# Weighting the experts of a top-2 mixture: from VectorE alone to VectorE, ScalarE and GpSimd

### What does this kernel compute?

```
logits = u @ router_w + router_b                # 8 per token
w      = two largest of softmax(logits), divided by their sum; the other six are 0
out    = x + sum over e of w[:, e] * (u @ expert_w[e] + expert_b[e])
```

### What was edited?

VectorE now takes experts 0 to 3 of each tile. ScalarE multiplies experts 4 to 7 by their weights with one activation each, from PSUM into a tile glate in SBUF (two of them, used in turn). GpSimd adds the four scaled tiles in two additions, and then adds the sum to VectorE's output tile. TensorE waits for both VectorE and ScalarE before it fills a ps_e buffer again. The transposes of the next chunk's weights stand between tiles 1 and 2, and the residual matmuls of the next chunk follow tile 3. ScalarE fetches the next chunk after its first tile. The loops are written out, chunk by chunk. Removed lines are those of the listing above and are left out here.

```diff
@@ -2034,6 +2034,7 @@
 def expert_ffn(nc, xt, cm, wf, u, out):
 
     E, J, T = 8, CH // P, N // P
+    EV = 4
     with ExitStack() as ctx:
         p = Place(nc, ctx)
         lg = p.sb("lg", [P, T, E])
@@ -2115,6 +2116,8 @@
             wts = [p2.sb(f"gwt{s}", [E, CH]) for s in range(2)]
             xr = [p2.sb(f"gxr{s}", [P, J, P]) for s in range(2)]
             o = [p2.sb(f"go{s}", [P, J, P]) for s in range(2)]
+            late = [p2.sb(f"glate{s}", [P, E - EV, P]) for s in range(2)]
+            part = p2.sb("gpart", [P, 2, P])
             ps_e = [p2.ps(f"ps_e{s}", [P, 2, CH]) for s in range(2)]
             ps_w = p2.ps("ps_w", [E, CH])
             ps_r = [p2.ps(f"ps_r{s}", [P, J, P]) for s in range(2)]
@@ -2125,91 +2128,148 @@
             r_copied = p2.sem("gr_copied")
             e_mul = p2.sem("ge_mul")
             e_used = p2.sem("ge_used")
+            e_scaled = p2.sem("ge_scaled")
             step = p2.sem("g_step")
+            late_step = p2.sem("g_late_step")
+            o_ready = p2.sem("go_ready")
             o_stored = [p2.sem(f"go_stored{s}") for s in range(2)]
...
+
+            def expert(x, e):
+                return ps_e[x % 2][:, e // 4, e % 4 * P:(e % 4 + 1) * P]
+
             with nc.Block() as block:
                 @block.tensor
                 def _(pe):
...
+                    def turn_weights(t):
+                        pe.wait_ge(fixed, 3 * t + 3)
+                        if t:
+                            pe.wait_ge(w_copied, t)
+                        for j in range(J):
+                            mm = pe.transpose(ps_w[:, j * P:(j + 1) * P], w1[t % 2][:, j, :], cm("ident"))
+                        mm.then_inc(w_mul, 1)
+
+                    def residual(t):
+                        pe.wait_ge(w_copied, t + 1)
+                        if t >= 2:
+                            pe.wait_ge(r_copied, t - 1)
+                        for j in range(J):
+                            some = slice(j * P, (j + 1) * P)
+                            pe.matmul(ps_r[t % 2][:, j, :], xf[t % 2][:, some], cm("ident"), start=True, stop=False)
+                            mm = pe.matmul(ps_r[t % 2][:, j, :], wts[t % 2][:, some], wf("expert_b", 0, P)[0:E, :],
+                                           start=False, stop=True)
+                        mm.then_inc(r_mul, 1)
+
+                    def experts(t, j):
+                        x = t * J + j
+                        if x >= 2:
+                            pe.wait_ge(e_used, x - 1)
+                            pe.wait_ge(e_scaled, x - 1)
+                        for h in (1, 0):
+                            mm = pe.matmul(ps_e[x % 2][:, h, :], uf[t % 2][:, j * P:(j + 1) * P],
+                                           wf("expert_w", h * CH, CH), start=True, stop=True)
+                        mm.then_inc(e_mul, 1)
+
+                    turn_weights(0)
+                    residual(0)
+                    for t in range(NC):
+                        experts(t, 0)
+                        experts(t, 1)
+                        if t + 1 < NC:
+                            turn_weights(t + 1)
+                        experts(t, 2)
+                        experts(t, 3)
+                        if t + 1 < NC:
+                            residual(t + 1)
 
                 @block.scalar
                 def _(act):
...
+                    def fetch(t):
+                        if t >= 2:
+                            act.wait_ge(e_mul, (t - 1) * J)
+                            act.wait_ge(r_mul, t - 1)
+                            act.wait_ge(e_used, (t - 1) * J)
+                            act.wait_ge(e_scaled, (t - 1) * J)
+                        act.activation(uf[t % 2][:, :], u[:, t * CH:(t + 1) * CH], ACT.Copy).then_inc(fixed, 1)
+                        act.activation(xf[t % 2][:, :], xt[:, t * CH:(t + 1) * CH], ACT.Copy).then_inc(fixed, 1)
+                        act.activation(w1[t % 2][:, :, :], wt[:, t * J:(t + 1) * J, :], ACT.Copy).then_inc(fixed, 1)
+
+                    def copy_weights(t):
+                        act.wait_ge(w_mul, t + 1)
+                        if t >= 2:
+                            act.wait_ge(r_mul, t - 1)
+                        act.activation(wts[t % 2][:, :], ps_w[:, :], ACT.Copy).then_inc(w_copied, 1)
+
+                    def copy_residual(t):
+                        act.wait_ge(r_mul, t + 1)
+                        if t >= 2:
+                            act.wait_ge(e_used, (t - 1) * J)
+                        act.activation(xr[t % 2][:, :, :], ps_r[t % 2][:, :, :], ACT.Copy).then_inc(r_copied, 1)
+
+                    def scale(t, j):
+                        x = t * J + j
+                        act.wait_ge(fixed, 3 * t + 3)
+                        act.wait_ge(e_mul, x + 1)
+                        if x >= 2:
+                            act.wait_ge(o_ready, x - 1)
+                        for e in range(EV, E):
+                            ins = act.activation(late[x % 2][:, e - EV, :], expert(x, e), ACT.Copy, scale=w1[t % 2][:, j, e:e + 1])
+                        ins.then_inc(e_scaled, 1)
+
+                    fetch(0)
+                    copy_weights(0)
+                    copy_residual(0)
+                    for t in range(NC):
+                        scale(t, 0)
+                        if t + 1 < NC:
+                            fetch(t + 1)
+                        scale(t, 1)
+                        if t + 1 < NC:
+                            copy_weights(t + 1)
+                        scale(t, 2)
+                        scale(t, 3)
+                        if t + 1 < NC:
+                            copy_residual(t + 1)
 
                 @block.vector
                 def _(dve):
...
+                    for t in range(NC):
+                        dve.wait_ge(r_copied, t + 1)
+                        dve.wait_ge(fixed, 3 * t + 3)
+                        if t >= 2:
+                            dve.wait_ge(o_stored[t % 2], 16 * (t // 2))
+                        for j in range(J):
+                            x = t * J + j
+                            dve.wait_ge(e_mul, x + 1)
+                            link = Steps(dve, step, x * (EV - 1))
+                            for e in range(EV):
+                                ins = dve.scalar_tensor_tensor(o[t % 2][:, j, :], expert(x, e), w1[t % 2][:, j, e:e + 1],
+                                                               xr[t % 2][:, j, :] if e == 0 else o[t % 2][:, j, :],
+                                                               ALU.mult, ALU.add)
+                                if e < EV - 1:
+                                    link(ins)
+                            ins.then_inc(e_used, 1)
+
+                @block.gpsimd
+                def _(pool):
+                    for x in range(NC * J):
+                        t, j = x // J, x % J
+                        link = Steps(pool, late_step, x * 2)
+                        pool.wait_ge(e_scaled, x + 1)
+                        if x:
+                            pool.wait_ge(o_ready, x)
+                        link(pool.tensor_tensor(part[:, :, :], late[x % 2][:, 0:2, :], late[x % 2][:, 2:4, :], ALU.add))
+                        link(pool.tensor_tensor(part[:, 0, :], part[:, 0, :], part[:, 1, :], ALU.add))
+                        pool.wait_ge(e_used, x + 1)
+                        pool.tensor_tensor(o[t % 2][:, j, :], o[t % 2][:, j, :], part[:, 0, :], ALU.add).then_inc(o_ready, 1)
 
                 @block.sync
                 def _(sp):
...
+                    for t in range(NC):
+                        sp.wait_ge(o_ready, (t + 1) * J)
+                        sp.dma_start(out[t * CH:(t + 1) * CH, :].rearrange("(j p) c -> p j c", p=P),
+                                     o[t % 2][:, :, :]).then_inc(o_stored[t % 2], 16)
                     for s in range(2):
...
+                        sp.wait_ge(o_stored[s], 16 * (NC // 2))
```

More of the change, by code:

```diff
@@ L2127, in expert_ffn @@
             e_used = p2.sem("ge_used")
+            e_scaled = p2.sem("ge_scaled")
             step = p2.sem("g_step")
+            late_step = p2.sem("g_late_step")
+            o_ready = p2.sem("go_ready")
             o_stored = [p2.sem(f"go_stored{s}") for s in range(2)]
-            o_ready = p2.sem("go_ready")
+            def expert(x, e):
+                return ps_e[x % 2][:, e // 4, e % 4 * P:(e % 4 + 1) * P]
             with nc.Block() as block:
@@ L2133, in _ @@
                 def _(pe):
[L2134 to L2157, removed]
@@ L2159, in _ @@
+                    turn_weights(0)
[9 more added lines that the diff above has]
+                            residual(t + 1)
                 @block.scalar
                 def _(act):
-                    act.sem_inc(e_mul, FREE * J)
@@ L2178, in _ @@
                 @block.vector
                 def _(dve):
[L2180 to L2201, removed]
@@ L2211, in _ @@
                     for s in range(2):
```

(2 more changed lines are left out.)

### What did one profiled run look like?

How to read it: one execution, slowest core, us unless ns; L and a number is a source line. 1 busy time by engine, 2 the same in 40 slices (tenths; PEclk the granted TensorE clock), 3 DMA queues, 4 the chain that set the end, 5 groups by cost and what they waited for, 6 DMA issues and landing times. The chain is left out here.

```text
span 8617.8 us, 98199 instructions
## 1 busy us (share of the span) xinstructions
PE 7143.3 (83%) x27680; PEld 3578.7 (42%) x27680; DVE 6866.0 (80%) x8721; ACT 5208.8 (60%) x6486; POOL 3444.0 (40%) x1486
## 2 busy tenths in 40 slices
PE   6899988987999999996659999999776677777767
PEld 2333333333333333332428999998333232232243
DVE  6999999986999999995565665565588888888857
ACT  2555555553555555553334555554599999999931
POOL 2999999990999999991000000000000000000000
PEclk9999999998899999998879999999899999999979
DMA  1323333320333233330012333332000000000000
GB/s 68 106 103 106 103 106 109 106 89 18 109 107 105 103 109 108 104 105 5 0 55 49 53 53 51 53 53 60 23 1 1 1 1 1 1 1 1 1 3 17
DMA packets 223747, 483.97 MB, mean 56 GB/s; under 512 B 21784, under 2 KB 95768, under 8 KB 221600
## 3 DMA queue, kind: packets, MB, share of 16 engines
q1 hardware_dynamic: 223424, 480.13, 18.9%
HBM read 461.17 MB, written 18.87 MB: 56 GB/s over the span
## 5 line engine op out<-in xcount | busy, mean ns | idle before, releaser
L578 DVE TENSOR_TENSOR_SCAN h_b<-ps_da_b,state_b,dbx_b 128x512 f32<-128x512 f32 x2048 | 2481.4, 1265 | 20.7 <-PE ps_y_b L406 18.1
L614 POOL TENSOR_TENSOR h_b<-h_b,c_all_b 128x1024 f32<-128x1024 f32 x1024 | 2395.5, 2358 | 112.8 <-ACT state_b L476 111.9
L489 ACT ACTIVATE ps_da_b<-delta_b,neg_a_b 128x512 f32<-128x512 f32 x2048 | 1403.5, 690 | 1521.6 <-DVE h_b L578 1509.9
L406 PE MATMUL ps_y_b<-h_b,common_sb 128*128 128x512 f32 x4096 | 2120.4, 656 | 141.4 <-ACT y_b L481 131.6
L406 PEld LDWEIGHTS ps_y_b<-h_b,common_sb 128*128 128x128 f32 x4096 | 794.3, 206 | 1461.6 <-issue 1242.1
L1878 ACT ACTIVATE u_tok<-u_tok 128x4096 f32<-128x4096 f32 (+5 forms) x427 | 1300.9, 3118 | 15.1 <-DVE u_tok L1950 14.4
L1950 DVE TENSOR_SCALAR u_tok<-g_rep,f_bias 128x1024 f32<-128x1024 f32 (+7 forms) x1708 | 1009.6, 656 | 222.3 <-PE ps_s L1920 220.0
L1667 DVE TENSOR_TENSOR v_lo<-s_ps_v,v_hi 128x512 fp32r<-128x512 f32 x1024 | 693.0, 692 | 571.4 <-ACT v_hi L1638 568.7
L1920 PE MATMUL ps_s<-u_tok,w 128*32 128x512 f32 (+3 forms) x6152 | 698.7, 568 | 384.7 <-ACT u_tok L1878 384.1
L1638 ACT ACTIVATE v_hi<-s_ps_v 128x512 fp32r<-128x512 f32 x1024 | 613.7, 600 | 658.9 <-PE s_ps_v L1574 601.1
L602 POOL TENSOR_TENSOR dbx_b<-u_b,b_all_b 128x1024 f32<-128x1024 f32 x384 | 904.9, 2357 | 0.2
(11 more groups left out here) (330 smaller groups left out, 9081.7 us busy)
## 6 DMA issues: line engine op xcount, KB each, us to landing
c_all_b<-bc_rows SPq DMA_DIRECT2D x512, 512.0 KB, 3.6
b_all_b<-bc_rows SPq DMA_DIRECT2D x384, 256.0 KB, 3.4
phi_in<-phi_table SPq DMA_DIRECT2D x256, 256.0 KB, 4.8
spectrum<-x_spec SPq DMA_DIRECT2D x32, 256.0 KB, 4.6
spec_in<-spectrum SPq DMA_DIRECT2D x64, 128.0 KB, 2.7
xt<-in_x_cm_dram SPq DMA_DIRECT2D x4, 1024.0 KB, 7.9
x_spec<-in_m_plus_dram SPq DMA_DIRECT2D x4, 1024.0 KB, 7.2
x_spec<-in_m_minus_dram SPq DMA_DIRECT2D x4, 1024.0 KB, 10.2
```

The costliest lines, as they stand in the source:

```text
L406: pe.matmul(ps_y[:, half, :], cm("ident"), h[H_AT[n]][:, half, :], start=(n == 0), stop=(n == NS - 1)).then_inc(y_summed, 1)
L489: act.activation(da[half][:, :], delta[s][:, half, :], ACT.Exp, scale=neg_a[:, k, half, n:n + 1]).then_inc(da_ready, 1)
L578: dve.tensor_tensor_scan(h[r][:, half, order], da[half][:, order], dbx[n % NR][:, half, order], state[:, k % 2, half, n:n + 1], ALU.mult, ...
L614: pool.tensor_tensor(h[H_AT[n]][:, :, :], h[H_AT[n]][:, :, :], halves(c_all[n // NQ % NR][:, n % NQ, :], 2), ALU.mult).then_inc(hc_ready, 2)
```

### What were the times without the change?

| | |
|---|---|
| Time, median of 3 runs | 8610.46 us (8610.40 to 8627.96) |
| The profiled execution: its time, its span | 8619.73 us, 8617.8 us |
| Busy in the whole span: TensorE, VectorE, ScalarE, GpSimd | 83%, 80%, 60%, 40% |
| The stage's first transposes start at | 8359.43 us |
| From one chunk's transposes to the next, chunks in turn | 16.2 us, 14.5 us |
| Granted TensorE clock in stretches of about those chunks | 0.89 to 0.90, 1.00 |
| ScalarE's five copies per chunk, busy together | about 2.4 us |

### Faster or slower?

Faster: a run takes 0.77% less time than it did.

| Kernel | Time, median | Ratio to before, interval | Last stage | One chunk |
|---|---|---|---|---|
| before | 8613.94 us (8610.40 to 8627.96, 4 runs) | | 258.4 us | 14.5 and 16.2 us in turn |
| changed | 8548.05 us (8545.35 to 8555.01, 4 runs) | 0.9923, 0.9909 to 0.9938 | 203.7 us | 11.5 us; 4 of 14 take 12.7 to 13.1 us |

The last stage is counted here from its first transposes to the end of the span of the profiled execution: 8617.80 - 8359.43 before, 8548.0 - 8344.34 after. The stage became 54.7 us shorter. A chunk is counted from its transposes to the next ones. The profiled execution after also reached the stage 15.1 us earlier; what that is, is told behind the experiments.

A forecast was written before the change was run, and what follows sets the result against it. The prediction took TensorE to bound the changed last stage: 7.0 + 3.3 + 0.5 us work and 1.3 us wait make 12.1 us a chunk. Saving 3.25 us on each of 15 chunks, 49 us, gives 8561 us, range 8541 to 8586.

The forecast's parts named there:

- VectorE's halved chain: Last stage: giving VectorE half the chained multiply-adds cuts its chain to 1.5 us a tile, under TensorE's time.
- TensorE would set the end: Last stage: VectorE, ScalarE and GpSimd all stay under TensorE, so TensorE sets the end at 12.1 us a chunk.
- the 7.0, 3.3 and 0.5 us of the forecast: TensorE's work per last-stage chunk: eight expert matmuls 7.0 us, residual 3.3 us, transposes 0.5 us.
- GpSimd's three additions: Last stage: additions of 256, 128 and 128 columns take 1.2 us a tile, 1.7 us with links.
- A wait of 1.3 us a chunk for the fetch: Transposes between tiles wait for ScalarE's fetch, ending about 3 us after tile 0's matmuls; tile 1 fills 1.7 us.
- Four activations: ScalarE's scaling in the last stage: about 0.37 us per activation, 1.5 us a tile.
- Full clock throughout: Last stage: TensorE idles far less than before, so every chunk was expected at full clock.
- The sum: Last stage: 3.25 us saved a chunk against a 15.35 us mean, 49 us over 15 chunks; head and final store stay.
- The lower end of the range: Whole kernel: 8541 us if the last stage's fetch gap vanishes.
- The other side: GpSimd's small additions cost 2.36 us each, stage 453 us, kernel near 8805 us; chance of slower 0.03.

### Why was the prediction right?

- **The measured cause.** The kernel went from 8613.94 to 8548.05 us, and 54.7 us of that is the last stage, from 258.4 to 203.7 us. The main cause is VectorE's halved chain, as predicted. Before, VectorE set the round: four tiles of 2.97 us each and 2.58 us in which it had nothing to do made a chunk of 14.5 us at full clock, and TensorE waited 37.4 us in all for VectorE to free the expert buffers. With four of the eight experts given to ScalarE and GpSimd and nothing else moved, that wait was gone, the stage was 32.6 us shorter (225.8 us), and a chunk at full clock would take an estimated 11.9 us. With the earlier transposes and residual matmuls alone, and all eight experts still on VectorE, the wait stayed at 33.8 us, the stage was 27.9 us shorter (230.5 us), and a chunk at full clock took 13.2 us: VectorE's idle time fell from 2.58 to 1.29 us.
- **That TensorE would set the end** was right. Of 11.5 us a chunk it is busy 10.78 us, as the 7.0, 3.3 and 0.5 us of the forecast add up to. With its last wait taken away by an earlier fetch, and all other work unchanged, a chunk took 10.63 us and the stage 188.3 us.
- **VectorE's chain, forecast at 1.5 us a tile,** was right (0.35 + 1.12 us). GpSimd's three additions, forecast at 1.7 us a tile with links, took 724 + 454 + 454 ns and two gaps of 0.08 us, 1.8 us together. The price per column was close, 2.3 ns forecast (2.36 us for 1024 columns), and (724 - 454) ns / 128 columns is 2.1 ns. A fixed part of about 180 ns an instruction (454 ns - 128 x 2.1 ns) had been left out of the additions and stood only in the links. The Trainium skill, "GPSIMD Engine Reference", section 3.1, gives 4497 ns for an addition of 2048 columns, an estimated 2.2 ns a column; this trace agrees.
- **A wait of 1.3 us a chunk for the fetch** was the right mechanism and mis-sized: it took 0.72 us. Four activations were priced at 0.37 us each in a row, 1.5 us of the 3 us until the fetch would end, which left as much for the fetch's three copies. The trace has 0.37 us for each activation, but they overlap, and four take 1.14 us; the copies of 0.65, 0.64 and 0.24 us overlap too and take 1.28 us. So a chunk at full clock took 11.5 us where 12.1 us was forecast.
- **Full clock throughout** was wrong. The argument was that TensorE would idle less. The granted clock still fell in 4 of 14 chunks, at 1.2 to 1.6 us each. With no wait left at all, when ScalarE fetched earlier, it fell in 3 of 14, each time behind the short matmuls of the residual; why in these and not in the others, which have the same matmuls, stays open. With the work split but transposes, a wait of 0.68 us and residual left in one stretch, the clock was near half for about 3.5 us in every chunk (windows at 0.52 and 0.53 of full speed). That cost about 1.7 us a chunk: 13.6 us. So most of what the new order gives beyond the split is clock, not waiting: of 22.1 us of the stage, an estimated 18 us (14 chunks at 1.7 us, less the 5.7 us that the changed kernel lost). And it is luck of the clock that the two savings taken alone, 32.6 and 27.9 us, nearly add up to 54.7 us: at full clock the order adds 0.4 us a chunk to the 2.6 us of the split. No run tried the clock by itself.
- **The sum** took 3.25 us off each of 15 chunks, 49 us, and let the stage's first start and its end stand. The stage gained 54.7 us. The 14 chunks from the second transposes to the sixteenth went from 214.9 to 166.9 us, 48.0 us, and what lies before and behind them from 43.5 to 36.7 us, 6.8 us, where the forecast had the fifteenth chunk's 3.25 us. That the mean chunk of 11.9 us came so near to 12.1 us is partly luck, two misses of opposite sign: about 8 us less waiting in the 14 chunks, 5.7 us more for the slow clock. The 8561 us were 13 us above the measured time: 5.7 us of that is the stage, the rest lies outside it. In the profiled executions that rest arose in the first layer, whose instructions are the same in both kernels, and the kernel before alone ranged over 21 us there and elsewhere from run to run (8600.77 to 8622.17 us). The lower end of the range, 8541 us, stood for a fetch wait that vanishes; with the wait in truth gone the kernel took 8538.27 us.
- **The other side**, GpSimd's small additions as costly as its large one of 2.36 us, didn't happen: 0.45 and 0.72 us.

### What carries over to other kernels?

When two engines hand a buffer back and forth, price each engine's own work per round first. Shortening the longer one gains only until the other's own work and its side jobs set the round; moving the side jobs out of the hand-over is the next gain. Compare such gains at equal clock before adding them: here 27.9 and 32.6 us alone seemed to add up to the 54.7 us together, but at full clock a round fell by 1.3 us, 2.6 us and 3.0 us. Read a chain of short instructions by the span of the whole chain in the timeline, not by the mean of one times their number.

Don't forecast "more busy, so full clock" without a row that shows it: here TensorE was busy all the time in one kernel, and the clock still fell in 3 of 14 rounds.

### What did the runs show of the hardware that had not been expected?

- The granted clock fell to the lower of TensorE's two levels (1.2 of 2.4 GHz) with no idle time before it: in a kernel that differed from the changed one only in that ScalarE fetched before it scaled tile 0, TensorE was busy 3.60 of 3.60 us in the stretch ahead, most of it the residual's short matmuls, and the next 3.9 us had a mean of 0.64. The Trainium skill, "TensorE: Matmul & The Clock Gate", section "HAM oscillation — how this bites in real kernels", puts such falls down to idle gaps between matmuls. These runs show one without a gap that the profile lists, so the measurement decides.
- How many chunks are hit differs from kernel to kernel: every other one before; 8 of 14, irregularly, with the loops alone written out and nearly the same chunks; every one with the work split and the transposes in their old place (13.6 us); 3 of 14 with the transposes moved and the work not split (13.2 us); 4 of 14 changed (11.5 us); 3 of 14 with the earlier fetch (10.63 us). The first two show nearly equal chunks, in the same order, hit differently.
- GpSimd working beside VectorE did not slow it: the chained multiply-add took 351 ns with GpSimd idle in this stage and 351 ns with GpSimd busy 6.5 us of each 11.5 us chunk.
